# Two middle graph-attention layers sum their neighbour slots on VectorE instead of TensorE; degree counting compares one-hot rows in word pairs

## What was changed

In the two middle layers (`pe_sums` false) VectorE itself reduces the weighted slots to one row of 256 per node (reading them with a stride of 1 KB innermost), rescales `acc` and adds. TensorE has only the `finish_tile` products left there, `work` is one buffer instead of three, and the two PSUM banks for sums go. The first layer keeps its sums on TensorE. In `count_edges` each edge column is stored twice side by side, so that the compare sees pairs of contiguous bf16 words in all three operands; the high part has 50 rows instead of 49, which takes the store of the zero row away; ScalarE issues the store of the runs on its own queue.

```diff
-HIST_HI, HIST_LO = 49, 64
+HIST_HI, HIST_LO = 50, 64
...
-        parts = {k: sb("e_part" + k, [EP, EC_PAD], BF16) for k in ("dh", "dl", "sh", "sl")}
+        parts = {k: sb("e_part" + k, [EP, EC_PAD, 2], BF16) for k in ("dh", "dl", "sh", "sl")}
...
-            sp.wait_ge(sems["runs"], 2 * RUN)
-            sp.dma_start(dr["runs"].rearrange("(p c) w -> p c w", p=EP), runs[:]).then_inc(runs_stored, 16)
             sp.wait_ge(sems["counts"], 2)
             for k, name in enumerate(("indeg", "outdeg")):
-                sp.dma_start(dr[name][0:HIST_HI * HIST_LO].rearrange("(h l) -> h l", h=HIST_HI),
-                             counts[:, k, :]).then_inc(sems["stored"], 16)
-                sp.dma_start(rows_of(dr[name][HIST_HI * HIST_LO:NP]), zrow[:, :]).then_inc(sems["stored"], 16)
-            sp.wait_ge(sems["stored"], 16 * 4)
+                sp.dma_start(dr[name].rearrange("(h l) -> h l", h=HIST_HI), counts[:, k, :]).then_inc(sems["stored"], 16)
+            sp.wait_ge(sems["stored"], 16 * 2)
...
-                st.do(nc.vector.tensor_copy(parts[k + "h"][:, 0:EC], part_i[:, 0:EC]))
+                st.do(nc.vector.tensor_copy(parts[k + "h"][:, 0:EC, :], over_dims(part_i[:, 0:EC], 2)))
...
-                        cols = parts[k][:, bass.ds((2 * i + b) * HB, HB)]
-                        ins = nc.vector.tensor_tensor(ones_at[k][b][:], over_dims(cols, w),
-                                                      over_slots(iota[:, 0:w], HB), ALU.is_equal)
+                        cols = parts[k][:, bass.ds((2 * i + b) * HB, HB), :]
+                        ins = nc.vector.tensor_tensor(
+                            ones_at[k][b][:].rearrange("p c (j z) -> p c j z", z=2),
+                            cols.unsqueeze(2).to_broadcast([EP, HB, w // 2, 2]),
+                            over_slots(iota[:, 0:w], HB).rearrange("p c (j z) -> p c j z", z=2), ALU.is_equal)
...
+            act.wait_ge(sems["runs"], 2 * RUN)
+            act.dma_start(dr["runs"].rearrange("(p c) w -> p c w", p=EP), runs[:]).then_inc(runs_stored, 16)
...
-        work = [sb(f"work{b}", [P, S, F]) for b in range(3)]
+        pe_sums = layer == "conv"
+        work = [sb(f"work{b}", [P, S, F]) for b in range(3)] if pe_sums else [sb("work", [P, S, F])] * 3
+        red = None if pe_sums else sb("red", [P, F])
...
-                if not first:
+                if not pe_sums:
+                    v.wait_ge(released[b], w.uses(a, b) + 2)
+                    slots = work[b][:].rearrange("p s f -> p f s")
+                    if first:
+                        st.add(v.tensor_reduce(acc[:], slots, X, ALU.add))
+                    else:
+                        st.add(v.tensor_reduce(red[:], slots, X, ALU.add))
+                        st.do(v.tensor_tensor(acc[:].rearrange(as_heads, h=H), acc[:].rearrange(as_heads, h=H),
+                                              over_dims(prob[:, S, :], D), ALU.mult))
+                        st.add(v.tensor_tensor(acc[:], acc[:], red[:], ALU.add))
+                elif not first:
                     v.wait_ge(summed, c)
                     v.wait_ge(added, c + 1)
...
             with tile_loop(nc, pe, 1, T) as t:
-                visit(pe, kp, t, sum_slots, first_pair(t - 1))
+                if pe_sums:
+                    visit(pe, kp, t, sum_slots, first_pair(t - 1))
+                else:
+                    for place in range(2):
+                        finish_tile(t - 1, place)
```

More of the change, by code:

```diff
@@ L43 @@
 EPS = 1e-5
-assert E == EP * EC and HIST_HI * HIST_LO >= N and EC_PAD % (2 * HB) == 0
+assert E == EP * EC and HIST_HI * HIST_LO == NP and EC_PAD % (2 * HB) == 0
 class Steps:
@@ L124, in count_edges @@
         counts = sb("e_counts_sb", [HIST_HI, 2, HIST_LO])
-        zrow = sb("e_zrow", [1, 64])
         ps = ctx.enter_context(nc.psum_tensor("e_ps", [HIST_HI, 2, 512], F32))
@@ L158, in _ @@
             st.add(nc.vector.memset(zero[:], 0.0))
-            st.add(nc.vector.memset(zrow[:], 0.0))
             for k in parts:
-                st.add(nc.vector.memset(parts[k][:, EC:EC_PAD], 16384.0))
+                st.add(nc.vector.memset(parts[k][:, EC:EC_PAD, :], 16384.0))
             v.wait_ge(sems["iota"], 1)
@@ L166, in _ @@
                 st.do(nc.vector.tensor_scalar(part_i[:, 0:EC], tile[:, 0:EC], 6, None, ALU.logical_shift_right))
-                st.do(nc.vector.tensor_copy(parts[k + "h"][:, 0:EC], part_i[:, 0:EC]))
+                st.do(nc.vector.tensor_copy(parts[k + "h"][:, 0:EC, :], over_dims(part_i[:, 0:EC], 2)))
                 st.do(nc.vector.tensor_scalar(part_i[:, 0:EC], tile[:, 0:EC], 63, None, ALU.bitwise_and))
-                st.do(nc.vector.tensor_copy(parts[k + "l"][:, 0:EC], part_i[:, 0:EC]))
+                st.do(nc.vector.tensor_copy(parts[k + "l"][:, 0:EC, :], over_dims(part_i[:, 0:EC], 2)))
             nc.vector.scalar_tensor_tensor(packed[:], src[:], float(RELS), rel[:], ALU.mult,
@@ L795, in edge_layer @@
         node = sb("node", [P, 2], I32)
-        banks = [ctx.enter_context(nc.psum_tensor(f"{layer}_ps{k}", [P, 512], F32)) for k in range(7 if nxt else 2)]
-        ps_sum = [bank[:, 0:F] for bank in banks[0:2]]
+        banks = [ctx.enter_context(nc.psum_tensor(f"{layer}_ps{k}", [P, 512], F32)) for k in range(5 if nxt else 2)]
         if nxt:
-            ps_t, ps_h = (bank[:, 0:F].rearrange("p (k c) -> p k c", k=2) for bank in banks[2:4])
-            ps = banks[4:7]
+            ps_t, ps_h = (bank[:, 0:F].rearrange("p (k c) -> p k c", k=2) for bank in banks[0:2])
+            ps = banks[2:5]
+        else:
+            ps_sum = [bank[:, 0:F] for bank in banks]
         loads = 16 * (len(VECTORS[layer]) + len(weights) + len(biases))
@@ L938, in softmax_sum @@
             def softmax_sum(st, t, chunks):
-                v.wait_ge(summed, chunks)
-                v.wait_ge(added, chunks + 1)
-                v.tensor_tensor(acc[:], acc[:], ps_sum[1], ALU.add).then_inc(added, 1)
+                if pe_sums:
+                    v.wait_ge(summed, chunks)
+                    v.wait_ge(added, chunks + 1)
+                    v.tensor_tensor(acc[:], acc[:], ps_sum[1], ALU.add).then_inc(added, 1)
                 st.do(v.reciprocal(part[:], den[:]))
                 st.do(v.tensor_scalar(part[:], part[:], kp["has_edges"][:, bass.ds(t, 1)], None, ALU.mult))
-                v.wait_ge(added, chunks + 2)
+                if pe_sums:
+                    v.wait_ge(added, chunks + 2)
                 return v.tensor_tensor(out[:].rearrange(as_heads, h=H), acc[:].rearrange(as_heads, h=H),
@@ L1153, in first_pair @@
                 return run
-            visit(pe, kp, 0, sum_slots)
+            if pe_sums:
+                visit(pe, kp, 0, sum_slots)
             with tile_loop(nc, pe, 1, T) as t:
-                visit(pe, kp, t, sum_slots, first_pair(t - 1))
+                if pe_sums:
+                    visit(pe, kp, t, sum_slots, first_pair(t - 1))
+                else:
+                    for place in range(2):
+                        finish_tile(t - 1, place)
             for place in range(2):
@@ L2360, in network @@
                 edge_layer(nc, io, dr, kp, name)
-COUNTS = {"conv": (11, 2, 3, 19, 0), "gat1": (11, 2, 4, 10, 8),
-          "gat2": (11, 2, 8, 14, 8)}
+COUNTS = {"conv": (11, 2, 3, 19, 0), "gat1": (13, 1, 4, 9, 8),
+          "gat2": (13, 1, 8, 13, 8)}
 DIRECT = ["x", "src", "dst", "edge_type_32", "edge_weight1", "node_vec",
```

## The program it belongs to

```python
def gat_conv(h, src, dst, fc_w, attn_l, attn_r, bias, heads, out_feats):
    feat = (h @ fc_w.T).reshape(n, heads, out_feats)
    el = jnp.sum(feat * attn_l, axis=-1)
    er = jnp.sum(feat * attn_r, axis=-1)
    e = jax.nn.leaky_relu(el[src] + er[dst], 0.2)
    m = jax.ops.segment_max(e, dst, num_segments=n)
    ex = jnp.exp(e - m[dst])
    ssum = jax.ops.segment_sum(ex, dst, num_segments=n)
    a = ex / ssum[dst]
    rst = jax.ops.segment_sum(feat[src] * a[..., None], dst, num_segments=n)
    return rst + bias.reshape(heads, out_feats)
h0 = gat_conv(inputs, src, dst, fc1_w, attn_l1, attn_r1, bias1, 8, 32)
h1 = relu(h0 + norm * (inputs @ wb0.T + bb0))          # norm = 1 / max(degree, 1)
h2 = gat_conv(h1, src, dst, fc2_w, attn_l2, attn_r2, bias2, 1, 256)
out = h2 + norm * (concatenate([inputs, h1]) @ wb1.T + bb1)
```

## Baseline

| | |
|---|---|
| time, median of 3 runs | 10313.51 us (10280.58 to 10322.89) |
| the profiled execution | 10205.21 us, its span 10203.4 us |
| busy: PE / DVE / ACT / POOL | 4723.2 / 4940.6 / 1260.0 / 5284.4 us |
| gathers of the two attention layers (L848) | 1856, 1001 ns each, idle before them 1131.3 us, of it 560.1 "issue" (0.30 us behind each) |
| slot sums of the two layers on TensorE (L1125) | 3712 matmuls, 1150.9 us busy |
| slots' reduction in the first layer (L903, VectorE, 128x2048 f32, innermost contiguous) | 2286 ns |
| count_edges | from the start to 229.8 us, where the store of the counts is issued |
| the 12.9 MB store of the edge runs | issued at 62.7 us on SyncE's queue; the DMA moves 135 GB/s from 100 to 150 us, 29 GB/s from 150 to 200 us |
| TensorE's work in count_edges, 100 to 150 us | 23.31 us busy for 422 matmuls |

### Its profile

The page is one execution under the profiler, slowest core; times in us unless marked ns, Lnnn a source line. Parts: engine busy times, 40 slices in busy tenths (PEclk is TensorE's granted clock), DMA queues, the critical chain, the costliest instruction groups (busy, mean ns, idle before and its releaser), DMA issues. The chain is left out here.

```text
span 10203.4 us, 95759 instructions
## 1 busy us (share of the span) xinstructions
PE 4723.2 (46%) x18992; PEld 3701.4 (36%) x18993; DVE 4940.6 (48%) x11530; ACT 1260.0 (12%) x2760; POOL 5284.4 (52%) x4989
## 2 busy tenths in 40 slices
PE   3172444444666665444455433333343445444534
PEld 3022333333555554333333332323233334343423
DVE  8525777774323333333333233333344656566644
ACT  1020111111000110000000000000011222222211
POOL 0215666665666675655555455556654465545310
PEclk6576677666777777666666666666666777667767
DMA  1113554542222221222222222222222222222100
GB/s 65 35 33 95 152 149 136 154 130 80 75 74 69 77 76 52 66 71 63 62 76 64 54 62 73 70 66 77 69 65 68 75 84 77 83 80 78 57 28 7
DMA packets 485807, 772.79 MB, mean 76 GB/s; under 512 B 296063, under 2 KB 316342, under 8 KB 482011
## 3 DMA queue, kind: packets, MB, share of 16 engines
q0 software_dynamic: 265536, 666.90, 23.5%
q10 hardware_dynamic: 19838, 70.21, 1.8%
q1 hardware_dynamic: 200345, 34.81, 1.8%
HBM read 822.37 MB, written 46.03 MB: 85 GB/s over the span
## 5 line engine op out<-in xcount | busy, mean ns | idle before, releaser
L848 POOL DMA_INDIRECT gat_rows<-scratch_gat,gat_index x1856 | 1858.1, 1001 | 1131.3 <-issue 560.1
L1726 POOL DMA_INDIRECT m_rows<-scratch_gat,m_index x928 | 1125.7, 1213 | 1063.6 <-DVE m_work L2016 523.7
L1125 PE MATMUL gat_ps<-gat_work,k_ident 128*128 128x256 f32 x3712 | 1150.9, 482 | 1098.3 <-DVE gat_work L919 718.0
L1125 PEld LDWEIGHTS gat_ps<-gat_work,k_ident 128*128 128x128 f32 x3712 | 909.2, 250 | 1359.8 <-issue 1011.6
L1270 POOL DMA_INDIRECT rel_rows<-scratch_x,rel_index x928 | 1011.7, 1090 | 482.3 <-issue 323.8
L848 POOL DMA_INDIRECT conv_rows<-scratch_kv,conv_index x928 | 932.7, 1005 | 555.3 <-issue 277.8
L1125 PE MATMUL conv_ps<-conv_work,k_ident 128*128 128x256 f32 x1856 | 670.2, 539 | 1013.5 <-DVE conv_work L919 759.1
L1125 PEld LDWEIGHTS conv_ps<-conv_work,k_ident 128*128 128x128 f32 x1856 | 513.1, 284 | 1171.0 <-issue 1023.2
L919 DVE TENSOR_TENSOR gat_work<-gat_rows,gat_psprob 128x2048 f32<-128x2048 f32 x232 | 530.6, 2287 | 796.4 <-ACT gat_psprob L1060 725.9
L1524 PE MATMUL rel_ps<-rel_factor,rel_rows 128*128 128x128 f32 x3712 | 604.0, 330 | 207.1 <-issue 127.0
L1524 PEld LDWEIGHTS rel_ps<-rel_factor,rel_rows 128*128 128x128 f32 x3712 | 572.4, 243 | 221.3 <-issue 158.6
(11 more groups left out here) (457 smaller groups left out, 8038.1 us busy)
## 6 DMA issues: line engine op xcount, KB each, us to landing
m_bc<-scratch_bc ACTq DMA_DIRECT2D x25, 2048.0 KB
gat_rows<-scratch_gat,gat_index POOLq DMA_INDIRECT x1856
conv_rows<-scratch_kv,conv_index POOLq DMA_INDIRECT x928
rel_rows<-scratch_x,rel_index POOLq DMA_INDIRECT x928
m_rows<-scratch_gat,m_index POOLq DMA_INDIRECT x928
scratch_runs<-e_runs_sb SPq DMA_DIRECT2D x1, 12890.6 KB
scratch_kv<-p_row ACTq DMA_DIRECT2D x25, 256.0 KB
gat_index<-scratch_slots SPq DMA_DIRECT2D x232, 4.0 KB
```

Source lines behind the costliest of these rows:

```text
L848: pool.indirect_dma_start(out=rows[b][:, s, :], out_offset=None, in_=table, in_offset=bass.IndirectOffsetOnAxis(ap=index[b][:, s:s + 1], a ...
L1125: ins = pe.matmul(ps_sum[min(b, 1)], ident, work[b][:, s, :], start=s == 0, stop=s == S - 1)
L1726: pool.indirect_dma_start(out=rows[b][:, s, :], out_offset=None, in_=dr["gat3"], in_offset=bass.IndirectOffsetOnAxis(ap=index[b][:, s:s + ...
```

## Forecast, written ahead of the run

GpSimd's gathers were taken to pace the middle layers, standing still around tile ends, and VectorE to bound counting; 10313 - 340 (middle layers) - 90 (counting) = about 9880 us, range 9720 to 10090.

## Timing with the edit

Change in run time: -4.5%.

The changed kernel takes 9840.15 us (median of 4 runs, 9808.15 to 9861.4) against 10309.02 us before (4 runs, 10280.58 to 10322.89): 469 us less, ratio 0.9546 with a 95% interval of 0.9508 to 0.9584. The two profiled executions differ by only 397 us (9806.4 against 10203.4 us of span), because the one of before was 104 us shorter than its median (10205.21 against 10309.02 us).

What follows compares the result with a forecast made beforehand.

Steps and rivals of the forecast that it cites:

- 340 us for the middle layers: Middle layers: some 9.5 us in each of 25 tiles of the first, 240 us, plus some 100 us in the second.
- 90 for counting: Counting stage: ends 100 us earlier, less perhaps 10 us for the degrees' loads meeting the runs' store; all on the path.
- The main cause: Middle layers, tile's end: TensorE's two chunks' slot sums precede the hidden rows' turning, delaying ScalarE's copy and the scatter, 8.06 us.
- The scatter's waits: GpSimd, middle layers: 8.06 us wait at a tile's end goes in the first; about 4 us per tile, ten tiles, in the second.
- the next gathers would win 1.5 us a tile more: First middle layer: ScalarE's exponential behind the copy delays weighing, row release and the next tile's first gathers by another 1.5 us.
- the wait at a tile's start: Middle layers: GpSimd's 7.5 us wait behind VectorE's end of the tile was to stay.
- The price of the reduction: VectorE, middle layers: reduction 2.29 us plus an add; a chunk needs about 8 us, hidden behind 10.4 us of gathers.
- The slower outcome that was named: Reduction takes 4.6 us, layers become VectorE bound over 232 chunks, pairs run no faster: about 10700 us; slower chance 0.05.
- Word pairs: Counting, bound by VectorE: at twice the rate each of 26 steps falls from 8.1 to 4.1 us, ending 100 us earlier.
- 10 us were put down for the loads of the degrees meeting it: After counting: the degrees' loads meet the rest of the runs' store, which may cost 10 us.

## Afterwards

### Why the prediction was right, and where a step missed

**The total.** Forecast were 9880 us, 9720 to 10090, measured are 9840.15. The sum had 340 us for the middle layers and 90 for counting. The two traces show 367.5 and 66.7 us. Of the 469 us between the medians, counting alone gave 73 in a run of its own (on a chip where the kernel before takes 10419.93 us), so the middle layers gave about 400 (469 - 73). How much they give differs from trace to trace: with the old code they took 3450.5 us in the one trace of the kernel before and 3535.4 us on the chip of the counting run, with the new 3073 to 3092 us in three runs; why the old code differs isn't settled.

**The main cause, right.** TensorE's slot sums stood in its queue ahead of the previous tile's products. Everything behind the products waited: ScalarE's copy of the turned hidden rows (471.4 us of idle time ahead of it before, 30.7 after), on ScalarE the next chunk's exponential behind that copy (VectorE waited 725.9 us for it before, 40.3 after), and GpSimd's scatter and next gathers. With the matmuls put back on a constant tile, into banks that nobody reads, and VectorE waiting for none of them, the middle layers went from 3083 back to 3476.7 us, near the 3535.4 us of the old code on that chip; with the same matmuls moved behind the products they took 3133.8 (on another chip), at much the same granted clock (0.66 to 0.68 in both). So it is the place in the queue that cost, not the work: the work alone is worth 41 us on the chip where the changed kernel's layers took 3092.4. The old kernel itself got 206 us faster (10419.93 to 10214.08 us) when only the second part of the products was moved ahead of the second of the two sums.

**Where the gain shows, half right.** It was said that the scatter's waits would go (8 us a tile in the first middle layer, 4 in the second), that the next gathers would win 1.5 us a tile more in the first, and that the wait at a tile's start stays. The scatter's waits fell from 341.9 to 111.5 us. In the tile looked at the wait at the start did stay (7.51 us before, 7.69 after), but over both layers GpSimd's waits for VectorE's weighing fell from 556.8 to 238.4 us, more than the 1.5 us per tile that was counted. Against that a new wait came, for the load of the index words (14.4 to 155.6 us). It isn't owed to the reduction: it was 136.9 us also in the old kernel with the second part of the products moved ahead, and 29.2 in the changed kernel with TensorE's matmuls put back ahead of the products, so it comes where GpSimd waits less for something else. The gathers of the first middle layer, before (4049 to 5806 us) and after (4021 to 5551 us):

```profile
L848 POOL DMA_INDIRECT gat_rows<-scratch_gat,gat_index x928 | 928.5, 1001 | 569.1 <-DVE gat_work L919 285.4 <-issue 276.5 <-DMA gat_index<-scratch_slots 7.1
L849 POOL DMA_INDIRECT gat_rows<-scratch_gat,gat_index x928 | 930.6, 1003 | 491.4 <-issue 310.0 <-DVE gat_work L920 93.2 <-DMA gat_index<-scratch_slots 87.6
```

240 us were forecast for this layer and 227.5 came, but by other terms, and so partly by luck: the idle time ahead of the scatters fell by 152 us (224.5 to 72.3) and not by 200, that for the weighing by 192 and not by 37, and the index words took back 80. In the second layer 140.0 us came where 100 were forecast from the scatters alone: they gave 78 (117.5 to 39.2), the waits for the weighing 126 (271.3 to 145.3), and the index words took back 61.

**The price of the reduction, wrong, and without effect.** It was priced as a contiguous pass, 2.29 us. Reading with a stride of 1 KB it takes 3.59 us. The Trainium skill names a mechanism that fits on its page "SBUF — State Buffer", section "Door 1: The DMA port swizzle": SBUF has lines of 16 bytes and each access that crosses to a new line pays a penalty. This case agrees in the direction: 3587 ns at 1 KB, 2277 ns contiguous. A chunk then needs about 9.2 us on VectorE (5044.33 to 5053.49 us from one weighing to the next), still below the 10.4 us of its eight gathers. With a contiguous read of the same size 304 us of VectorE's work went and the layers took 3072.8 us instead of 3083.0, where two traces of the changed kernel itself differ by 9. The slower outcome that was named needed 4.6 us for the reduction. Its sum was loose: 232 chunks of 2 us more make 10313 + 464 = 10777 us, not about 10700, and by the measured chunk 4.6 us would give an estimated 9.2 + 1.0 = 10.2 us, not over 10.4.

**Word pairs, nearly right.** Counting was said to be bound by VectorE's compares, and to shrink with them. A step was said to fall from 8.1 to 4.1 us and fell to 2 x (1.241 + 1.008) = 4.5. The counts' store was issued at 137.0 instead of 229.8 us, 92.8 us earlier where 100 were said. That contiguous bf16 words in all three operands are compared at near twice the rate agrees with the Trainium skill, "VectorE: DVE Perf Modes", section "What auto-detection actually checks", by which the double rate wants every tensor 16-bit with step 1; the broadcast of one column over a row had step 0.

**The 12.9 MB store of the edge runs, mis-sized.** 10 us were put down for the loads of the degrees meeting it. It was the small store of the counts, ahead of these loads, that met it, and it cost 25: issued at 137.0 us, it let the next load go at 164.9, 27.9 us later, where before it had taken 2.9 (229.8 to 232.7). SyncE's queue before and after:

```profile
229.81 0.26 SPq L142 DMA_DIRECT2D scratch_indeg<-e_counts_sb  x1
...
232.73 0.36 SPq L270 DMA_DIRECT2D n_degall<-scratch_indeg  x1
```

```profile
136.97 0.28 SPq L139 DMA_DIRECT2D scratch_indeg<-e_counts_sb  x1
...
164.90 0.36 SPq L268 DMA_DIRECT2D n_degall<-scratch_indeg  x1
```

So the first layer's gathers start 66.7 us earlier, 92.8 less these 25, where the forecast had 90. In the changed kernel the DMA is at work until then with the compute engines idle:

```profile
140.00:160.00 20.00, 0.00 (x0) 0.00 (x0) 0.00 (x0) 0.00 (x0) 0.00 (x0) 0.50 0.33 143
```

(busy time of PE, PEld, DVE, ACT and POOL, granted clock, DMA share, GB/s). With the runs' store held back until the counts had landed, the counts took 3.2 us (137.93 to 141.12), but a load behind them took 100.5 us and the first gathers started 73 us later, at 842.2 us. That ScalarE's own queue did not spare the counts' store agrees with the Trainium skill, "DMA: Bandwidth & Descriptors", section "Queues, rings and completion order": a transfer's semaphore increment lands only after every earlier write of that DMA engine, across its queues. Whether the counts or only the increment came late, no run here shows.

### What to carry to other kernels

Look at what stands in an in-order queue ahead of the product on which three engines depend, not at how busy the engine is: TensorE was busy 43% of the middle layers (1472 of 3451 us), and its sums still held the whole chain, because they were issued ahead of the products of the tile before. Moving work to an engine that has time left is one cure. Issuing it behind the urgent work is another: matmuls in that place cost only 41 us here, with results that nobody reads; the kernel with its real sums there was not measured. A small transfer whose landing ends a stage should not start while a large one is in flight, whichever queue carries that; holding the large one back moved the collision to the next small transfer here. A large store held back until those loads are done too was not measured.

### What the hardware showed beyond what was expected

- TensorE's records do not show how long its sums lasted. In the tile looked at, two sums start at 5223.11 us and are recorded as over at 5233.34 (5223.11 + 10.23), the transposes behind them start at 5233.18, yet ScalarE's copy came only at 5241.63, 8.1 us behind their recorded end (5233.56). VectorE, which waits for the first sum, copied it only 6.8 us behind the start of the two:

```profile
5229.93 0.42 DVE L929 COPY gat_acc<-gat_ps 128x256 f32<-128x256 f32 x1 [1.13 <-issue]
```

  With an empty queue a copy of the same size came 0.73 us behind its transposes' start (5069.74 to 5070.47, the tile's input rows in the changed kernel). What TensorE did in the rest of the time isn't settled.
- The granted clock in the middle layers was 0.67 and 0.66 before and 0.51 and 0.50 after, near the lower level of 1.2 GHz. The records of the products hardly differ: those with the turned hidden rows take 634 ns in the middle (median) in both. Those of the transposes of the hidden rows do, 273 ns before and 447 after, and it cost nothing that shows.
- A load of one word per node held SyncE's queue for 100.5 us while the 12.9 MB store was in flight, and for 5.5 us (233.90 to 239.43) with none. The load just before it, as large and with the same pattern, held the queue for 1.03 us (from 142.67 us on) though the store had been issued at 139.7.
- The first layer, with the same instructions in every kernel, took 1597 and 1636 us in the first two traces, 1689 to 1705 in four on one chip of the experiments and 1602 and 1606 in two on the other. Stage times are to be compared on one chip.
